# Mixture-of-experts loop taken two tiles at a time, with every step a pair ahead

**Trace summary.** How to read it: one execution, slowest core, us unless ns; L and a number is a source line. 1 busy time by engine, 2 the same in 40 slices (tenths; PEclk the granted TensorE clock), 3 DMA queues, 4 the chain that set the end, 5 groups by cost and what they waited for, 6 DMA issues and landing times.

```text
span 533.8 us, 9296 instructions
## 1 busy us (share of the span) xinstructions
PE 401.4 (75%) x2574; PEld 321.0 (60%) x2574; DVE 305.6 (57%) x1073; ACT 258.6 (48%) x762; POOL 263.1 (49%) x315
## 2 busy tenths in 40 slices
PE   4765885686966642099999999985989988989565
PEld 3654764564645431087777877864877767777443
DVE  2487775485755764055666666652656655656343
ACT  2364674464644511055556656652656655566300
POOL 5089443515425267235555655560655655556500
PEclk9997897968969765589999999996999999999955
DMA  7999983101001014245565444425343443443198
GB/s 279 358 255 170 164 188 131 43 1 42 23 20 39 8 42 112 62 108 152 156 161 162 128 122 126 125 89 139 102 120 118 126 120 104 121 125 91 46 330 294
DMA packets 56120, 68.08 MB, mean 128 GB/s; under 512 B 7556, under 2 KB 44296, under 8 KB 55768
## 3 DMA queue, kind: packets, MB, share of 16 engines
q1 hardware_dynamic: 44848, 42.59, 33.2%
q0 software_dynamic: 8368, 20.03, 11.0%
q10 hardware_dynamic: 2856, 4.87, 2.6%
HBM read 37.03 MB, written 36.65 MB: 138 GB/s over the span
## 4 chain that ended last, share of the span: by engine, by line
PE 57%; DVE 16%; issue 7%; DMA 6%; another core or an unknown queue 5%; ACT 5%; SPq 3%; POOL 0%; DVEq 0%; POOLq 0%; ACTq 0%
PE bank L612 8%; PE bank L596 7%; PE bank L613 6%; PE bank L597 6%; PE bank L599 6%; PE bank L605 5%; DMA late<-token_sums 3%; PE bank L604 3%; PE bank L588 3%; PE bank L454 2%; DVE x_sb L997 2%; DVE st L943 2%; SPq L274 2%; PE bank L495 2%
## 5 line engine op out<-in xcount | busy, mean ns | idle before, releaser
L1085 DVE SCALAR_TENSOR_TENSOR hid<-bank,late,sil 128x256 f32<-128x256 f32 x158 | 76.4, 484 | 70.4 <-ACT sil L770 39.8
L403 POOL DMA_INDIRECT rows_second<-late x79 | 76.8, 972 | 66.3 <-DVE late L1094 41.7
L407 POOL DMA_INDIRECT token_sums<-late x79 | 76.7, 971 | 66.3 <-DVE late L1096 44.5
L770 ACT ACTIVATE sil<-bank,late 128x256 f32<-128x256 f32 x158 | 75.4, 478 | 43.7 <-PE bank L599 35.1
L776 ACT COPY hT<-bank 128x256 f32<-128x256 f32 x158 | 58.9, 373 | 61.4 <-PE bank L605 48.8
L395 POOL DMA_INDIRECT rows_first<-rows,slot x64 | 62.4, 975 | 48.8 <-ACT rows L658 29.6
L612 PEld LDWEIGHTS bank<-w_sb,hT 128*128 128x128 f32 x316 | 47.5, 188 | 56.8 <-issue 56.5
L612 PE MATMUL bank<-w_sb,hT 128*128 x316 | 65.7, 290 | 20.2 <-issue 10.6
L596 PE MATMUL bank<-w_hi,x_hi 128*128 x158 | 77.5, 490 | 0.0
L1079 DVE TENSOR_TENSOR x_lo<-bank,x_hi 128x128 fp32r<-128x128 f32 x158 | 46.0, 291 | 52.9 <-ACT x_hi L765 35.3
L597 PE MATMUL bank<-w,x_hi 128*128 x158 | 63.6, 403 | 0.0
(11 more groups left out here) (158 smaller groups left out, 731.5 us busy)
## 6 DMA issues: line engine op xcount, KB each, us to landing
late<-rows_second SPq DMA_DIRECT2D x79, 129.5 KB
late<-rows_first SPq DMA_DIRECT2D x79, 66.5 KB
w<-in_L_ffn_w SPq DMA_DIRECT2D x2, 2048.0 KB, 20.0
late<-token_sums SPq DMA_DIRECT2D x16, 256.0 KB, 4.3
out<-x_sb ACTq DMA_DIRECT2D x16, 256.0 KB, 3.9
rows_second<-nobody_second SPq DMA_DIRECT2D x16, 129.5 KB
nobody_first<-late SPq DMA_DIRECT2D x1, 2061.5 KB
x_sb<-in_x SPq DMA_DIRECT2D x1, 2048.0 KB, 11.9
```

The lines of the kernel that those rows point to most:

```text
L403: pool.indirect_dma_start(out=xs2_dram, out_offset=bass.IndirectOffsetOnAxis(ap=xg[:, u, 0:1].bitcast(I32), axis=0), in_=xg[:, u, TOK:TOK ...
L407: pool.indirect_dma_start(out=s_dram, out_offset=bass.IndirectOffsetOnAxis(ap=xg[:, u, TOK:TOK + 1].bitcast(I32), axis=0), in_=xg[:, u, YA ...
L770: act.activation(sil[:, t % 2, :], bank[2 + t % 2][:, 0:M], ACT.Silu, scale=xg[:, t % XRING, RS:RS + 1]).then_inc(sil_ok, 1)
L1085: dve.scalar_tensor_tensor(out=hid[:, t % 2, :], in0=bank[2 + t % 2][:, M:2 * M], scalar=xg[:, t % XRING, RS:RS + 1], in1=sil[:, t % 2, :] ...
```

**Old kernel.**

| what | before |
|---|---|
| median of three runs | 534.65 us |
| profiled execution, its time and its span | 535.54 us, 533.8 us |
| TensorE matmul busy over the span | 401.4 us (75%) |
| VectorE, ScalarE, GpSimd busy | 305.6, 258.6, 263.1 us |
| first transpose to last down-projection, pass 1 | 226.24 to 359.76 us |
| the same, pass 2 | 365.64 to 502.81 us |
| TensorE waiting for the copy of turned activations, 250 to 350 us | 5.0 us in 9 waits |
| granted TensorE clock, 250 to 300 us | 1.00 |

**Reference program.**

```python
gate_logits = jnp.einsum('bsd,de->bse', x, wg)
top_vals, top_idx = jax.lax.top_k(gate_logits, 2)
top_w = softmax(top_vals)
dense_w = jnp.sum(one_hot(top_idx, 16) * top_w[..., None], axis=-2)
out = 0
for e in range(16):                       # w0[e], w1[e]: 128 x 256, wo[e]: 256 x 128
    h = silu(x @ w0[e]) * (x @ w1[e])
    out = out + dense_w[..., e:e + 1] * (h @ wo[e])
```

**Modification.** The tiles of each pass are grouped in pairs (79 is odd, so the last group of a pass has one tile). The turned rows of a pair share one PSUM bank and are split by one ScalarE and one VectorE instruction; the turned activations of a pair share one bank and are copied by one ScalarE instruction; the results of a pair share one bank. Hidden activations still use one bank a tile. TensorE's order becomes `hidden(g)`, `turn_h(g-1)`, `down(g-2)`, `turn_x(g+2)`, with g a pair. The ring has 16 buffers, and the buffers of the last stage lie in the ring's memory.

```diff
--- before.py
+++ after.py
@@ -20,7 +20,7 @@
 TOK, G1, RS, XAT, YAT = 2, 3, 4, 5, P + 5
 ROW1 = P + 5
 ROW2 = 2 * P + 3
-XRING = 12
+XRING = 16
 RB = 4
 TAIL = 4
 GR = 8
@@ -144,16 +144,17 @@
         row_at = sb("row_at", [1, 2, TL], I32)
 
 
-        late = sb("late", [P, XRING * (YAT + D) + TAIL * TPC * D])
-        xg = late[:, 0:XRING * (YAT + D)].rearrange("p (u n) -> p u n", u=XRING)
-        s_in = late[:, XRING * (YAT + D):].rearrange("p (n j d) -> p n j d", n=TAIL, j=TPC)
+        late = sb("late", [P, XRING * (YAT + D)])
+        xg = late[:, :].rearrange("p (u n) -> p u n", u=XRING)
+
+        s_in = late[:, 0:TAIL * TPC * D].rearrange("p (n j d) -> p n j d", n=TAIL, j=TPC)
 
         pad = late[:, 0:PADS * ROW1].rearrange("p (e n) -> p e n", n=ROW1)
-        x_hi = sb("x_hi", [P, 2, P], F32R)
-        x_lo = sb("x_lo", [P, 2, P], F32R)
+        x_hi = sb("x_hi", [P, 2, 2 * P], F32R)
+        x_lo = sb("x_lo", [P, 2, 2 * P], F32R)
         sil = sb("sil", [P, 2, M])
-        hid = sb("hid", [P, 2, M])
-        hT = sb("hT", [P, 2, M])
+        hid = sb("hid", [P, 4, M])
+        hT = sb("hT", [P, 2, 2 * M])
 
         bank = [ctx.enter_context(nc.psum_tensor(f"bank{n}", [P, CHUNK], F32)) for n in range(8)]
 
@@ -229,6 +230,10 @@
         def batch(n):
 
             return n // 2 if n % 2 == 0 and live(n) else None
+
+
+        PAIRS = [range(f + i, min(f + i + 2, f + TL)) for f in (0, TL) for i in range(0, TL, 2)]
+        HALF = len(PAIRS) // 2
 
         def x_piece(n):
             return n if n < 4 else 4 if n < 8 else 5
@@ -582,56 +587,64 @@
                 if n > 0:
                     pe.load(expert_of[u:u + n], exp_v[0:1, t:t + n])
 
-            def turn_x(t):
-
-                pe.wait_ge(xg_in[t % XRING], (t // XRING + 1) * 16)
-                pe.transpose(bank[t % 2][:, 0:P], xg[:, t % XRING, XAT:XAT + P], ident[:, :]).then_inc(xgt_ps, 1)
-
-            def hidden(t):
-                weights_at[t] = pe.snap(expert_of[t % GR], min_val=0, max_val=(E - 1) * 2 * D)
-                at = weights_at[t] * (M // D)
-
-                pe.wait_ge(xhi_ok, t + 1)
-                h, b, w = bank[2 + t % 2][:, :], t % 2, bass.ds(at, 2 * M)
-                pe.matmul(h, x_hi[:, b, :], hi_v[:, w], start=True, stop=False)
-                pe.matmul(h, x_hi[:, b, :], lo_v[:, w], start=False, stop=False)
-                pe.wait_ge(xlo_ok, t + 1)
-                pe.matmul(h, x_lo[:, b, :], hi_v[:, w], start=False, stop=True).then_inc(h_ps, 1)
-
-            def turn_h(t):
-
-                pe.wait_ge(hid_ok, t + 1)
-                pe.transpose(bank[4 + t % 2][:, 0:P], hid[:, t % 2, 0:P], ident[:, :])
-                pe.transpose(bank[4 + t % 2][:, P:M], hid[:, t % 2, P:M], ident[:, :]).then_inc(ht_ps, 1)
-
-            def down(t):
-                at = weights_at.pop(t)
-                pe.wait_ge(ht_ok, t + 1)
-                past(pe, ye_ok, t - 1)
-                y = bank[6 + t % 2][:, 0:D]
-                pe.matmul(y, hT[:, t % 2, 0:P], w2_v[:, bass.ds(at, D)], start=True, stop=False)
-                pe.matmul(y, hT[:, t % 2, P:M], w2_v[:, D:][:, bass.ds(at, D)],
-                          start=False, stop=True).then_inc(ye_ps, 1)
+            def turn_x(g):
+
+                for n, t in enumerate(PAIRS[g]):
+                    pe.wait_ge(xg_in[t % XRING], (t // XRING + 1) * 16)
+                    mm = pe.transpose(bank[g % 2][:, n * P:(n + 1) * P], xg[:, t % XRING, XAT:XAT + P], ident[:, :])
+                mm.then_inc(xgt_ps, 1)
+
+            def hidden(g):
+                pe.wait_ge(xlo_ok, g + 1)
+                for n, t in enumerate(PAIRS[g]):
+                    weights_at[t] = pe.snap(expert_of[t % GR], min_val=0, max_val=(E - 1) * 2 * D)
+                    at = weights_at[t] * (M // D)
+                    past(pe, hid_ok, t - 1)
+                    h, w, k = bank[2 + t % 2][:, :], bass.ds(at, 2 * M), slice(n * P, (n + 1) * P)
+                    pe.matmul(h, x_hi[:, g % 2, k], hi_v[:, w], start=True, stop=False)
+                    pe.matmul(h, x_hi[:, g % 2, k], lo_v[:, w], start=False, stop=False)
+                    pe.matmul(h, x_lo[:, g % 2, k], hi_v[:, w], start=False, stop=True).then_inc(h_ps, 1)
+                    if t % GR == 2 or t % GR == 6:
+                        load_experts(t + 2)
+
+            def turn_h(g):
+
+                for n, t in enumerate(PAIRS[g]):
+                    pe.wait_ge(hid_ok, t + 1)
+                    for k in range(2):
+                        mm = pe.transpose(bank[4 + g % 2][:, n * M + k * P:n * M + (k + 1) * P],
+                                          hid[:, t % 4, k * P:(k + 1) * P], ident[:, :])
+                mm.then_inc(ht_ps, 1)
+
+            def down(g):
+                pe.wait_ge(ht_ok, g + 1)
+                past(pe, ye_ok, PAIRS[g - 2][-1] + 1 if g >= 2 else 0)
+                for n, t in enumerate(PAIRS[g]):
+                    at = weights_at.pop(t)
+                    y = bank[6 + g % 2][:, n * D:(n + 1) * D]
+                    pe.matmul(y, hT[:, g % 2, n * M:n * M + P], w2_v[:, bass.ds(at, D)], start=True, stop=False)
+                    mm = pe.matmul(y, hT[:, g % 2, n * M + P:(n + 1) * M], w2_v[:, D:][:, bass.ds(at, D)],
+                                   start=False, stop=True)
+                mm.then_inc(ye_ps, 1)
 
             pe.wait_ge(expert_ok, 1)
             pe.wait_ge(row_ok, 1)
             pe.wait_ge(e2_in, 2 * 16)
             pe.wait_ge(e_lo, E)
             load_experts(0)
-            for first in (0, TL):
-                end = first + TL
+            for first in (0, HALF):
+                end = first + HALF
                 turn_x(first)
-                for t in range(first, end + 2):
-                    if t + 1 < end:
-                        turn_x(t + 1)
-                    if t < end:
-                        hidden(t)
-                        if t % GR == 2 or t % GR == 6:
-                            load_experts(t + 2)
-                    if first <= t - 2:
-                        down(t - 2)
-                    if first <= t - 1 < end:
-                        turn_h(t - 1)
+                turn_x(first + 1)
+                for g in range(first, end + 2):
+                    if g < end:
+                        hidden(g)
+                    if first <= g - 1 < end:
+                        turn_h(g - 1)
+                    if first <= g - 2:
+                        down(g - 2)
+                    if g + 2 < end:
+                        turn_x(g + 2)
 
             pe.wait_ge(ye_ok, TILES)
             for n in range(NCH):
@@ -759,10 +772,11 @@
                 r = act.snap(at[e - E // 2], min_val=e * CAP, max_val=e * CAP + CAP - P)
                 act.dma_start(xs1_dram[bass.ds(r, P), :], pad1_dram[e * P:(e + 1) * P, :]).then_inc(pads1b_in, 16)
 
-            def x_copy(t):
-
-                act.wait_ge(xgt_ps, t + 1)
-                act.copy(x_hi[:, t % 2, :], bank[t % 2][:, 0:P]).then_inc(xhi_ok, 1)
+            def x_copy(g):
+
+                n = len(PAIRS[g]) * P
+                act.wait_ge(xgt_ps, g + 1)
+                act.copy(x_hi[:, g % 2, 0:n], bank[g % 2][:, 0:n]).then_inc(xhi_ok, 1)
 
             def silu(t):
 
@@ -770,21 +784,24 @@
                 act.activation(sil[:, t % 2, :], bank[2 + t % 2][:, 0:M], ACT.Silu,
                                scale=xg[:, t % XRING, RS:RS + 1]).then_inc(sil_ok, 1)
 
-            def ht_copy(t):
-
-                act.wait_ge(ht_ps, t + 1)
-                act.copy(hT[:, t % 2, :], bank[4 + t % 2][:, 0:M]).then_inc(ht_ok, 1)
-
-            for first in (0, TL):
-                end = first + TL
+            def ht_copy(g):
+                n = len(PAIRS[g]) * M
+                act.wait_ge(ht_ps, g + 1)
+                past(act, ye_ps, g - 1)
+                act.copy(hT[:, g % 2, 0:n], bank[4 + g % 2][:, 0:n]).then_inc(ht_ok, 1)
+
+            for first in (0, HALF):
+                end = first + HALF
                 x_copy(first)
-                for t in range(first, end + 1):
-                    if t + 1 < end:
-                        x_copy(t + 1)
-                    if t < end:
-                        silu(t)
-                    if t > first:
-                        ht_copy(t - 1)
+                x_copy(first + 1)
+                for g in range(first, end + 1):
+                    if g < end:
+                        for t in PAIRS[g]:
+                            silu(t)
+                    if first <= g - 1:
+                        ht_copy(g - 1)
+                    if g + 2 < end:
+                        x_copy(g + 2)
 
             out_v = out.rearrange("b c (s h) w -> c b s (h w)", s=SPB)
             for n in range(NCH):
@@ -1073,39 +1090,42 @@
             place(LAST)
             tables()
 
-            def x_rest(t):
-
-                dve.wait_ge(xhi_ok, t + 1)
-                dve.tensor_tensor(x_lo[:, t % 2, :], bank[t % 2][:, 0:P], x_hi[:, t % 2, :].bitcast(F32),
```

(35 more changed lines are left out.)

**After the run.** New time over old: 1.0053, so slower.

The changed kernel takes 538.55 us (median of 42 runs, 533.0 to 545.69), against 534.92 us for the kernel before in the same series. The ratio is 1.0053, with a 95% interval of 1.0033 to 1.0072: slightly slower, where 519 us was forecast. The spans of the profiled executions are 537.3 and 533.8 us.

A forecast was written before the change was run, and what follows sets the result against it. The prediction took TensorE to bound the expert loop at 1.47 us a tile, with stalls on top. From 534.65 us it took 22 for fewer stalls and added 7 at the ends: 519 us, range 510 to 530.

The forecast's parts named there:

- TensorE sets the pace at 1.47 us a tile where nothing stalls: Expert loop: TensorE sets the pace; no matmul is removed, so 158 times 1.47, or 232 us, stays.
- the 0.19 us a tile beyond it: Expert loop: tiles take 1.66 us against 1.47 without stalls; the difference is stall, about 30 us over 158 tiles.
- A late start of ScalarE of 0.95 us is a fixed disturbance, which two microseconds of slack absorb: Copy of turned activations: late starts of 0.95 us no longer reach TensorE with about two microseconds before their use.
- The forecast gain of 20 to 25 us in the steady part: Steady expert loop: most of the roughly 30 us stall goes, a gain of 20 to 25 us.
- The prediction's strongest way to a slower end: Hidden activations' two banks: late issue hits as before, only the ends' cost stays, some 540 us; slower given 0.07.
- The ends cost 7 us: Start and drain of both passes: later first hidden step and paired results before scatters add together about 7 us.
- The drain was put at 1 to 2 us a pass: End of each pass: paired results, each scatter holding GpSimd 0.97 us, add 1 to 2 us, exposed before the next stage.
- The sum: Whole kernel: 534.65 minus 22 plus 7, or about 519 us.
- A sixth to a fifth left of a stall of 30 us: Steady part: a hidden tile's bank is reused as soon as before, so a sixth to a fifth of the stall remains.
- The larger ring changes nothing in steady state: Ring of buffers in the expert loop: enlarging it removes no wait seen in steady state.

**Why the prediction was wrong.**

**The main cause.** With tiles in pairs the kernel went from 534.92 to 538.55 us, because what the pairs relieve was not what set the pace in the passes. The pace is set by late signals that come with GpSimd's indirect scatters: TensorE's matmuls are done, but the engines that wait for them hear of it some 2 us late, at times more. With all scatters in place, where these signals come regularly, four tiles take about 6.4 us, 1.6 us each, while TensorE alone needs 1.47 us. With seven of eight scatters left out of the second pass, that pass took 120.7 us, against 136.0 us for the first pass of the same run and 137.3 us in the changed kernel, the late signals were gone and TensorE never stood still. With one of the three hidden matmuls of each tile left out instead, a pass still took 133 to 134 us. On top of that the pairs let four scatters pile up behind TensorE's end in each pass, and the gaps behind the two passes grew from 5.9 and 5.8 us to 10.1 and 9.9 us. In the profiled executions that is 8.3 us lost; the passes gave back 3.6 us, and the start and the last stage took 1.2 us less: 3.5 us more in all.

**TensorE sets the pace at 1.47 us a tile where nothing stalls: right, and misread.** The steady tiles did take 1.47 us, and the changed kernel's fastest pairs take 2.94 us. But the 0.19 us a tile beyond it was put down to a lack of slack. In the changed kernel the stall beyond 1.47 us vanished with the scatters; for the kernel before this is inferred, as no run took its scatters out.

**A late start of ScalarE of 0.95 us is a fixed disturbance, which two microseconds of slack absorb: this is the step that failed.** The lateness was not ScalarE's, as the trace of the kernel before already shows:

```profile
287.05 0.27 PE L605 MATMUL bank<-ident,hid 128*128 128x128 f32 x1
...
287.36 0.37 ACT L776 COPY hT<-bank 128x256 f32<-128x256 f32 x1 [0.19 <-PE bank L605]
...
288.52 0.27 PE L605 MATMUL bank<-ident,hid 128*128 128x128 f32 x1
```

The first copy begins 0.04 us after its transposes end. The next transposes end at 288.79 and their copy begins at 289.59, 0.80 us later. In the changed kernel VectorE and ScalarE start together, 1.9 and 1.7 us after the end of the matmuls they wait for, while TensorE's own records run on. The hold was longer where there was more room for it: in pass 1 ScalarE's late starts followed 0.85 to 1.05 us of idle time before the change, VectorE's up to 2.6 us after it, and then once in four tiles. Each time that costs about 0.5 us, four tiles in 6.37 us in place of 5.9. The forecast gain of 20 to 25 us in the steady part became some 6 us, the 3.6 us of the two passes and 1.3 us for each later first hidden step. The Trainium skill, page "Perfetto Trace Analysis", section "Summary: the profiler window per engine type", says that a matmul's end in a profile is estimated and that the spreading of its semaphore is not in it. The trace agrees in so far as the hold is in no record of TensorE and shows only as idle time of the engines behind it.

**Where the late signals bite.** The prediction's strongest way to a slower end was that late issue would hit the two banks of the hidden activations as before and only the ends' cost would stay, at 540 us. The time is near that, but not by that sum: the ends cost more, the passes gave a little back, and the banks are only a part. In pass 2 TensorE stood 8.3 us in 5 waits for a product. Around the three longest of them, of 1.9 to 2.3 us, the granted clock fell to 1.2 GHz (0.5) for 3.4 us each, which the window from 400 to 450 us shows as 0.93. With a third bank for the hidden activations these 8.3 us became 3.6 us, and the kernel took 535.12 us beside 535.45 us for the one before. In pass 1 the holds stayed 6.3 to 6.4 us apart with three banks too.

**The ends cost 7 us: right in kind, too small in size.** The first hidden step of a pass begins 2.3 to 2.7 us after its first transpose in place of 0.9 to 1.4 us, so 1.3 us a pass and not 2. The drain was put at 1 to 2 us a pass and measured 4.2 and 4.1 us. What was missed is that down-projections run two pairs, four tiles, behind; at the drain TensorE does them in 0.45 us each, and GpSimd needs 1.27 us for each scatter. With the last four tiles of each pass written to spare rows through ScalarE's queue, the gap behind pass 2 was 5.9 us again and the ratio went from 1.0053 to 0.9878; by the medians of all runs it went from 1.0068 to 0.9945. The Trainium skill, page "DMA: Bandwidth & Descriptors", section "SWDGE vs HWDGE vs iDMA", says that GpSimd computes the descriptors of its transfers in software and appends them to rings in SBUF, a path that transfers issued by SyncE or ScalarE do not use. The trace agrees in so far as GpSimd is busy for 0.97 us a scatter of 128 rows. That these rings are what holds TensorE's signals up, no run here shows.

**The sum.** Its terms, 534.65 minus 22 plus 7, make 519.65 us and not 519. A sixth to a fifth left of a stall of 30 us would be a gain of 24 to 25 us and not 20 to 25. Neither changes the outcome.

**The larger ring changes nothing in steady state: near right.** Alone in the kernel before it gave a ratio of 0.9968 (0.994 to 0.9996), at most a small gain.

**What stays open.** The scatters bring the late signals, but whether through the building of descriptors, the transfers' writes or the completion signals wasn't told apart; the run that left them out took away all three at once. It also freed the ring's buffers earlier, but that is not what let TensorE run on, as TensorE waited for no load in the steady part of either pass of the changed kernel. Each of the ten regular holds of pass 1 ended 1.9 to 2.0 us after the fourth scatter of a run had begun, and GpSimd's next scatter waited for VectorE, that is for the end of the hold; how the two are coupled is not shown. TensorE's reads of expert numbers into registers are excluded as the cause: with them left out the ratios were 1.0048 and, in the kernel before, 1.005.

**What to carry to other kernels.**

When an engine seems to pace a loop, look at what else runs once a tile, outgoing transfers included, and take it away in one run: here 1.47 us of matmuls stood beside scatters with which a tile took 1.6 us. A wait that grows when you give it slack may be somebody else's pace; take work from the supposed bottleneck, and if the time stays, it wasn't one. Where a consumer starts late, look first at when its producer ended. And count what a deeper pipeline leaves to the slowest engine at each drain, above all in front of a barrier.

**What the hardware showed that was not expected.**

While GpSimd issues indirect scatters back to back, TensorE's semaphore signals reach ScalarE and VectorE some 2 us late, at times more, several within 0.2 us, with no trace of it in TensorE's own records. Four scatters 1.27 us apart were followed by such a hold again and again, with a tile's matmuls at 1.47 us and at 1.24 us alike, and in 100 us with one scatter in eight there was none.
